# Adjacency load queued behind the fifth group of x, batch-one weights computed directly behind the exponential, and nine unread TensorE products added

**Profiler page.** One profiled execution on the slowest core, in us unless ns is written; L12 is line 12 of the kernel. 1 busy time (PEld: TensorE's weight loads), 2 busy tenths in 40 slices (PEclk: granted clock), 3 DMA queues, 4 the chain that ended last, 5 costly groups with the idle time before them and its releaser, 6 DMA issues.

```text
span 66.0 us, 1070 instructions; the slowest of 8 cores (62.9 to 66.0 us)
## 1 busy us (share of the span) xinstructions
PE 34.9 (53%) x290; PEld 20.7 (31%) x290; DVE 45.2 (68%) x211; ACT 40.7 (62%) x144; POOL 11.3 (17%) x32
## 2 busy tenths in 40 slices
PE   0001486837176249989963499999997800000000
PEld 0001275625153223963310235534553600000000
DVE  0099599999982999999999998006903298244820
ACT  2409789999993693989789960159704333890100
POOL 4239930000040000000120000028000000506000
PEclk9999999999999999999999955999999996555555
DMA  0899999999999999999997000000000000000040
GB/s 0 241 153 252 277 302 154 192 203 190 168 190 184 164 166 169 146 174 181 186 159 139 2 10 0 0 0 0 5 0 0 0 0 0 0 10 10 5 148 16
DMA packets 2889, 6.92 MB, mean 105 GB/s; under 512 B 320, under 2 KB 832, under 8 KB 2880
## 3 DMA queue, kind: packets, MB, share of 16 engines
q0 software_dynamic: 1152, 4.19, 39.1%
q1 hardware_dynamic: 1584, 2.49, 14.2%
q10 hardware_dynamic: 144, 0.13, 0.6%
HBM read 10.75 MB, written 0.26 MB: 167 GB/s over the span
## 4 chain that ended last, share of the span: by engine, by line
DVE 29%; DMA 25%; PE 23%; issue 8%; SPq 5%; POOL 3%; ACT 1%; POOLq 1%; DVEq 0%; ACTq 0%
DMA sb_xs<-x 25%; PE bank L803 17%; DVE sb_arena L561 8%; SPq L204 4%; DVE sb_arena L442 3%; DVE sb_z L423 2%; PE bank L895 2%; DVE sb_e L678 2%; POOL sb_invl L256 2%; PE bank L900 1%; PE bank L808 1%; DVE sb_res L718 1%; DVE sb_pairs L417 1%; POOL sb_nn L258 1%; DVE sb_zpairs L430 1%
## 5 line engine op out<-in xcount | busy, mean ns | idle before, releaser
L789 PE MATMUL bank<-sb_id,sb_arena 128*128 128x128 f16 x64 | 8.1, 310 | 9.3 <-DVE sb_arena L442 9.2
L803 PE MATMUL bank<-sb_arena 128*128 128x512 f16 x32 | 10.4, 453 | 1.1 <-DVE sb_arena L561 1.0
L561 DVE TENSOR_SCALAR sb_arena<-sb_raw,sb_whi 128x512 f16<-128x512 bf16 x32 | 10.3, 350 | 0.1
L417 DVE BATCH_NORM_STATS2 sb_pairs<-sb_xs 128x6 f32<-128x256 f32 x16 | 6.4, 420 | 5.4 <-DMA sb_xs<-x 5.4
L322 ACT ACTIVATE sb_zlo<-sb_arena,sb_delta 128x128 f16<-128x128 f16 x32 | 9.7, 386 | 0.0
L789 PEld LDWEIGHTS bank<-sb_id,sb_arena 128*128 128x128 f16 x64 | 6.4, 142 | 9.7 <-issue 6.3
L803 PE MATMUL bank<-sb_arena,sb_zlo 128*128 128x512 f16 x32 | 8.8, 411 | 0.3 <-DVE sb_zlo L566 0.3
L295 ACT ACTIVATE sb_arena<-sb_z 128x127 f32<-128x127 f32 x28 | 8.2, 293 | 0.0
L289 ACT ACTIVATE sb_zT<-bank 128x1024 f16<-128x1024 f16 x8 | 8.1, 1008 | 0.2 <-PE bank L789 0.2
L423 DVE TENSOR_SCALAR sb_z<-sb_xs,sb_pairs 128x128 f32<-128x128 f32 x32 | 7.8, 281 | 0.0
L283 ACT ACTIVATE sb_arena<-sb_z 128x512 f16<-128x512 f32 x8 | 5.0, 624 | 4.3 <-DVE sb_z L423 4.3
(11 more groups left out here) (131 smaller groups left out, 53.7 us busy)
## 6 DMA issues: line engine op xcount, KB each, us to landing
sb_raw<-adj POOLq DMA_DIRECT2D x8, 512.0 KB, 19.9
sb_xs<-x SPq DMA_DIRECT2D x7, 256.0 KB, 6.7
sb_w_all<-weights SPq DMA_DIRECT2D x1, 257.0 KB, 6.3
out<-sb_res SPq DMA_DIRECT2D x2, 128.0 KB, 2.3
sb_xs<-x ACTq DMA_DIRECT2D x1, 128.0 KB, 2.7
sb_xs<-x SPq DMA_DIRECT2D x1, 128.0 KB, 2.5
```

The source lines that it names most:

```text
L417: dve.bn_stats(pairs[:, k, :], pair(xs, k, 0)).then_inc(stats_ready, 1)
L561: dve.tensor_scalar(mask[:, t, :], raw[:, t, :], 0.0, whi[:, t:t + 1], ALU.is_gt, ALU.mult).then_inc(masks_ready, 1)
L789: last = pe.transpose(pZT[g % 2][:, n * P:(n + 1) * P], split[:, g * GT + k, half, :], id16[:, :])
L803: return pe.matmul(pAgg[:, :], features, edges, start=start, stop=stop)
```

**Timings so far.**

| what | value |
|---|---|
| time, median of 3 runs | 67.78 us (67.18 to 68.33) |
| profiled execution | 67.83 us, span of its slowest core 66.0 us |
| busy over the span | TensorE 34.9 us, weight loads 20.7, DVE 45.2, ACT 40.7, GpSimd 11.3 |
| DMA engines | 80% busy in 0 to 10 us, full from 10 to 35 us, 20% in 35 to 40 us, then near 0 |
| granted TensorE clock | 1.00 to 35 us, 0.79 in 35 to 40 us, 0.87 in 40 to 45 us, 1.00 in 45 to 50 us |
| last product of the aggregation | ends at 50.0 us; the epilogue takes the other 16 us |

**Task.**

```python
h = relu(layernorm(x))
logx = logmap0(h)                    # arccosh(h0) * h[1:] / |h[1:]|
Wx = logx[:, 1:] @ W_gcn             # a tangent vector, mapped to the hyperboloid and back
h_in = logmap0(proj(expmap0([0, Wx])))
hh = h_in @ W_att
e = hh @ a[:128] + (hh @ a[128:]).T
att = softmax(where(adj > 0, e, -9e15), axis=1)
emb = proj(elu(att @ hh))
out = x + expmap0(sigmoid(logmap0(emb)))
```

**Change tried.** The adjacency transfers are issued when x group 4 has landed, not group 1. In the batch's chain of column scalars the weight (`w`, `whi`) is computed ahead of the inverse `zhi[..., 0]`, `zlo[..., 0]`. `wsq` and its product `pWsq` move from behind the third high part to an earlier place on ACT and TensorE. ACT does `corrections(0)` and `squares(6)` earlier; the second batch's scalars are spread in another way between the masks; the mean's column and row are picked up apart and later. `fill(3)` stands at three places: 128x512 f16 products of a zero tile into a bank that nothing reads.

```diff
@@ -23,7 +23,7 @@
 WEIGHTS_AFTER = 2
 
 
-ADJ_AFTER = 1
+ADJ_AFTER = 4
 
 
 TERMS = 3
...
@@ -322,9 +324,15 @@
                     last = act.activation(zlo2[:, t, :], zhi[:, t, :], ACT.Copy, scale=delta[:, t:t + 1])
                 last.then_inc(scaled, 1)
 
-            def mean_row(turn):
+            def weights_squares():
+                act.wait_ge(w_in, 16)
+                act.activation(wsq_junk[:, :], wg_s[:, 1:1 + PROBES], ACT.Square, accum_out=wsq[:, :]).then_inc(wsq_ready, 1)
+
+            def mean_column(turn):
                 act.wait_ge(mean_made, turn + 1)
                 act.activation(mcol_junk[:, :], pMean, ACT.Copy, accum_out=mcol[:, :]).then_inc(mcol_ready, 1)
+
+            def mean_row(turn):
                 act.wait_ge(mW_made, turn + 1)
                 act.activation(mW[0][:, :], pMW, ACT.Copy).then_inc(mW_kept, 1)
 
...
@@ -344,30 +352,32 @@
             high(5)
             keep_zT(4)
             weights_of(0)
+            weights_squares()
             squares(5)
             high(6)
             keep_zT(5)
+            squares(6)
             high(7)
-            squares(6)
+            corrections(0)
             keep_zT(6)
             lengths(1)
             roots(1)
             keep_zT(7)
             logarithms(1)
-            corrections(0)
+            corrections(1)
             weights_of(1)
-            for g in range(1, SPLIT):
-                corrections(g)
-            act.wait_ge(w_in, 16)
-            act.activation(wsq_junk[:, :], wg_s[:, 1:1 + PROBES], ACT.Square, accum_out=wsq[:, :]).then_inc(wsq_ready, 1)
+            corrections(2)
+            corrections(3)
             for b in range(2):
                 act.wait_ge(probed, PARTS[b + 1])
                 act.activation(probe_sq[:, batch(b), :], pProbe[b][:, :, TERMS:COLS], ACT.Square).then_inc(
                     probe_squared, 1)
             corrections(4)
+            mean_column(0)
+            corrections(5)
+            corrections(6)
             mean_row(0)
-            for g in range(SPLIT + 1, GROUPS):
-                corrections(g)
+            corrections(7)
 
             def finish(turn):
                 act.wait_ge(summed, turn + 1)
...
@@ -535,17 +546,17 @@
                 chain.start(dve.tensor_scalar(iq[:, q], ic[:, q], IC_SCALE, None, ALU.mult))
                 yield
                 chain.end()
-
-                chain.start(dve.tensor_copy(zhi[:, q, 0], iq[:, q]))
-                yield
-                chain.end()
-                dve.tensor_tensor(zlo[:, q, 0], iq[:, q], zhi[:, q, 0], ALU.subtract).then_inc(iq_ready, 1)
-                yield
                 dve.wait_ge(p_ready, b + 1)
                 chain.start(dve.scalar_tensor_tensor(w[:, q], pp[:, q], W_SCALE, c[:, q], ALU.mult, ALU.mult))
                 yield
                 chain.end()
                 dve.tensor_copy(whi[:, q], w[:, q]).then_inc(w_ready, 1)
+                yield
+
+                chain.start(dve.tensor_copy(zhi[:, q, 0], iq[:, q]))
+                yield
+                chain.end()
+                dve.tensor_tensor(zlo[:, q, 0], iq[:, q], zhi[:, q, 0], ALU.subtract).then_inc(iq_ready, 1)
                 yield
                 dve.wait_ge(w_ready, b + 1)
                 dve.tensor_tensor(dw[:, q], w[:, q], whi[:, q], ALU.subtract)
...
@@ -635,15 +646,17 @@
             low(7)
             some(second, 1)
             run(squares(7), islice(second, 2))
-            run(masks_of(1))
-            run(masks_of(2), second)
-            run(masks_of(3), second, second)
+            run(masks_of(1), islice(second, 2))
+            run(masks_of(2), islice(second, 3))
+            run(masks_of(3), islice(second, 4))
+            some(second, 1)
             corrections(0)
+            some(second, 4)
+            run(masks_of(4), second)
             for _ in second:
                 pass
-            run(masks_of(4))
             corrections(1)
-            run(masks_of(5))
+            run(masks_of(5), checks)
             corrections(2)
             corrections(3)
             run(masks_of(6), checks)
...
@@ -799,6 +812,13 @@
                                          probe[:, :], start=(half == 0), stop=(half == 1))
                 last.then_inc(probed, 1)
 
+            def fill(n):
+
+                pe.wait_ge(spare_ready, 1)
+                pe.wait_ge(d_ready, 1)
+                for _ in range(n):
+                    pe.matmul(bank[7][:, :], id16[:, :], spare[:, :], start=True, stop=True)
+
             def neighbours(t, features, edges, start, stop):
                 return pe.matmul(pAgg[:, :], features, edges, start=start, stop=stop)
 
...
@@ -852,32 +872,35 @@
             maximum()
             probes(4)
             transposes(5)
+            pe.wait_ge(wsq_ready, 1)
+            pe.matmul(pWsq, ones[:, :], wsq[:, :], start=True, stop=True).then_inc(wsq_made, 1)
             high_part(0)
             pe.wait_ge(c_split, 1)
             for n in range(SPLIT):
                 sum_of_all(n)
             probes(5)
+            fill(3)
             transposes(6)
             transposes(7)
+            fill(3)
             probes(6)
             high_part(1)
             probes(7)
             high_part(2)
             high_part(3)
+            fill(3)
             low_part(0, 1)
-            pe.wait_ge(wsq_ready, 1)
-            pe.matmul(pWsq, ones[:, :], wsq[:, :], start=True, stop=True).then_inc(wsq_made, 1)
             high_part(4)
-            low_part(1, 2)
             pe.wait_ge(c_split, 2)
             for n in range(SPLIT, GROUPS):
                 last = sum_of_all(n)
             last.then_inc(mean_made, 1)
+            low_part(1, 2)
+            high_part(5)
             low_part(2, 3)
-            high_part(5)
-            mean_products(0)
             low_part(3, 4)
             high_part(6)
+            mean_products(0)
             low_part(4, 5)
             low_part(5, 6)
             high_part(7)
```

More of the change, by code:

```diff
@@ L106, in layer @@
         a2 = w_all[:, 4 * F:]
+        spare = sb("spare", [P, ROWS], f16)
         idf, id16, ones = sb("idf", [P, P]), sb("id16", [P, P], f16), sb("ones", [P, P])
@@ L152, in layer @@
         adj_in = [sem(f"adj_in{n}") for n in range(GROUPS)]
-        w_in, id_ready, power_set = sem("w_in"), sem("id_ready"), sem("power_set")
+        w_in, id_ready, power_set, spare_ready = (sem(n) for n in ("w_in", "id_ready", "power_set", "spare_ready"))
         wa2_made, wa2_ready, v_made, w2_made = sem("wa2_made"), sem("wa2_ready"), sem("v_made"), sem("w2_made")
@@ L229, in _ @@
             pool.memset(ones[:, :], 1.0).then_inc(id_ready, 1)
+            pool.memset(spare[:, :], 0.0).then_inc(spare_ready, 1)
             pool.memset(power[:, 0, :], 0.5)
@@ L403, in _ @@
                 act.activation(logit, logit, ACT.Exp).then_inc(gen_weights, 1)
+                mean_column(1)
                 mean_row(1)
```

**After the run.** Faster: a run takes 3.4% less time than it did.

The changed kernel takes 65.2 us (median of 4 runs, 64.92 to 65.36) against 67.58 us for the kernel before on the same chip (4 runs): ratio 0.966, 95% interval 0.956 to 0.975, so faster by about 2.4 us. Ratios here are taken over the fast runs alone, so a ratio can differ a little from the quotient of two medians. Its profiled execution took 65.09 us, with a span of 63.3 us on its slowest core. The changed kernel's lines are numbered higher: 417 is now 428, 561 is 572, 803 is 823, 789 is 802, and the fill is 820.

The account below looks back on a forecast made before the run. One line bounds the end: x landing, VectorE's weights and masks, TensorE's 64 products, epilogue at 50.0 us. 1.6 + 1.5 + 1.1 - 0.6 = 3.6 us, less 0.6 for slack: 67.8 - 3.0 = 64.8 us, range 63.0 to 66.6.

Parts of the forecast that it names:

- three gains: Terms of the sum: 1.6 us from x landing earlier, 1.5 from TensorE's pause, 1.1 from the lower clock behind it.
- The pause: TensorE stood 2.0 us for the weights' squares; with that product moved forward, high part 4 follows its masks, about 1.6 us.
- The lower clock behind the pause: TensorE after the pause: 8 products took 3.14 us against 1.75, costing 1.4 us; most goes without pause and with fills.
- the fills would be needed to hold the clock: TensorE: most of the lower clock's 1.4 us goes "without the pause, and with fills".
- x landing earlier: VectorE's mid-kernel waits for x, 2.1 us, go when x is ahead of adjacency; some 0.5 us is given back.
- ScalarE and the order of the masks: ScalarE's work ahead of the second batch's lengths, and masks of group 1 waiting for it, give back some 0.5 us.
- The fills: Nine unread products on TensorE cost about 0.22 us each, 2.0 us in all, perhaps 0.6 outside pauses.
- The DMA engines are full throughout, the last adjacency lands near 36 us either way: Adjacency transfers: not needed before the first mask near 24 us, so issuing them later does not move their end.
- The rival: Adjacency doesn't catch up, masks from group 4 wait until about 38 us, pause and lower clock return: 69.5 us; slower 0.05.
- thin slack: VectorE and ScalarE must feed masks and corrections at TensorE's pace with nearly no slack; 0.6 us taken off.

**Why the prediction was right in its size and wrong in one of its three gains.**

The main cause of the gain is that the weights' squares and the product that needs them were moved ahead. In the kernel before, ScalarE did the squares only after twelve corrections, and TensorE, whose instructions are carried out in the order in which this kernel writes them, stood 2.05 us in front of a product that only the guard needs, while the masks of group 4, which the next products read, were being made. Moved alone in the kernel before, that pair brought 67.16 us to 64.55 (ratio 0.958, 0.952 to 0.965); the whole change has 65.2 us against 67.58 (ratio 0.966, 0.956 to 0.975). The rest of the change adds nothing to that which the runs can show.

- **The pause, forecast at about 1.6 us (1.5 in the sum): right mechanism, close in size.** On the slowest core group 4's first product starts at 36.10 us instead of 37.53, 1.43 us sooner, with its first mask at the same time (35.21 and 35.28).
- **The lower clock behind the pause, forecast at most of 1.4 us (1.1 in the sum): right.** In the kernel before, TensorE's last stretch, from the weights' squares' product on, lasts 12.72 us on the slowest core, where the clock fell, and 11.29 us on a core where it held: 1.43 us. Of this the changed kernel gets 1.22: from group 4's first product to the last it takes 11.26 us instead of 12.48. That the pause lowers the clock was shown by filling it with nine unread products while the late squares stayed: the clock held at 1.00 on all eight cores between 35 and 45 us and the kernel took 66.04 us against 67.13 (ratio 0.983, 0.977 to 0.989). By these times the clock's share is 1.1 of the 2.6 us that moving the squares brings; on the slowest cores of the kernel before and the changed one it is 1.22 of 2.65. That the fills would be needed to hold the clock was wrong for the changed kernel: without any fill its granted clock reads 1.00 on all cores from 20 to 45 us. The Trainium skill, "TensorE: Matmul & The Clock Gate", section "Wait — 56ns, not 53.3ns?", puts 512-column products at 426.7 ns from start to start at 1.2 GHz and 215.7 ns at 2.4 GHz; the traces agree, with 0.43 us and 0.22 us.
- **x landing earlier, forecast at 2.1 us of waiting less 0.5 us, so 1.6 us: this step failed.** VectorE did lose its waits for x in mid-kernel, but group 4's first mask on the slowest core came at 35.21 against 35.28. Two things ate the gain. First, the step read the slowest core as if it were all of them: only two cores of the kernel before had the second batch's weights late (34.3 and 34.6 us, the others 33.0 to 33.6), and the time is that of the slowest core whatever slows it. Second, the changed kernel has a chain that x does not touch: sums, probe, first fill, transposes, ScalarE's copy, lengths; behind it VectorE waits 1.8 us for `y`, ScalarE's inverse lengths, where 0.5 was forecast for ScalarE and the order of the masks, and the second batch's weights came at 33.7 to 34.9 us on all eight cores, later than on most cores before. Without the fills the wait for `y` was 0.5 us, so the 0.5 was met and the other 1.3 us are the first fill, 1.28 us long. With the adjacency early again the changed kernel took 65.41 us (ratio 0.971, 0.965 to 0.977), and putting the adjacency later in the kernel that has only the squares moved left it where it was (64.33 us and ratio 0.959, against 64.55 us and 0.958).
- **The fills, forecast at 0.6 us outside pauses: a term too small.** Without them the changed kernel takes 64.08 us (ratio 0.950, 0.943 to 0.956), about 1.1 us less by the ratios; on the core that was the slowest of the changed kernel, group 4's masks then start 1.5 us sooner (33.69 against 35.21). The first three stand right ahead of the transposes on which the second batch hangs, and cost 0.43 us each, 1.28 us together, not the 0.22 us that was read from later products: TensorE was still at its half rate there. Taking out these three alone gave 64.10 us (ratio 0.958, 0.952 to 0.963).
- **"The DMA engines are full throughout, the last adjacency lands near 36 us either way": wrong.** Issue began at 10.16 us instead of 4.41, when x had almost drained; the engines' share in 10 to 15 us fell from 1.00 to 0.70 on the slowest core, and the transfers ended after 38 us, on two cores after 40. The rival, that masks would wait for adjacency and the kernel take 69.5 us, did not come about: on the slowest core the masks of group 4 start at 35.21, no later than before, and wait for no adjacency. But the wait is there on others: VectorE waited 0.8 and 1.4 us for adjacency on two cores of the changed kernel, and without the fills such a wait stands in the chain of the slowest core. The Trainium skill, "DMA: Bandwidth & Descriptors", section "Issuing engines are not separate DMA queues", says that transfers issued by the sync and gpsimd engines run on the same 16 DMA engines and interleave; the traces agree, in that with the adjacency early x's last group landed at 20.98 us on the slowest core, and with it held back the first 11 us moved 213 GB/s, 2.3 MB, as much as x and the weights have. What is gained for x is therefore taken from adjacency.

The total came out near the forecast (65.2 against 64.8 us) because pause and clock gave 2.65 us on the slowest core, where 1.5 + 1.1 had been summed for them; that part was understood. The rest is luck: of the 1.6 us for x, which did not come, 1.2 had been taken off again, 0.6 for the fills and 0.6 for thin slack.

What stays open: why the same pause lowered the clock on four cores and not on the other four; whether the other two fills cost anything (64.10 us and ratio 0.958 with them, 64.08 and 0.950 without, intervals overlapping); and what the new order of the second batch is worth by itself; it was not run alone. All of the change but its fills gave 0.950 (0.943 to 0.956), the moved squares alone 0.958 (0.952 to 0.965), which leaves the order and the transfers somewhere between nothing and about 1 us.

**What to carry to other kernels.**

Look in TensorE's order for a small product that waits for an engine's low-priority work: it holds up everything written behind it, and the pause can also cost the clock afterwards, here 1.43 us on the slowest core. Take away the pause before filling it, and put unread products only where TensorE truly waits and nothing on another engine hangs on what follows, priced at the rate that TensorE has at that place. And when a time is that of the slowest of several cores, look at every core before a wait of the slowest is taken for a gain.

**What the runs showed of the hardware.**

- The granted clock in the rows is not to be trusted ahead of its first change: it says 1.00 from 0 to 35 us in all traces, yet in the changed kernel three 512-column products at 26.41 us took 1.28 us (0.43 each) and eight 128-column transposes 0.87 us (0.109 each), which is the half rate. The next three fills, at 29.09, took 0.81 us, as at the full rate. The eight transposes between the two took 0.52 us (28.57 to 29.09). So TensorE rose from 1.2 to 2.4 GHz at about 28.6 to 29.1 us, in the first stretch in which it worked nearly without a gap, and the clock column does not show it. The Trainium skill, "TensorE: Matmul & The Clock Gate", section "Seeing it yourself", warns that clock events in a trace have been seen to be unreliable; by the durations above the trace agrees.
- A pause of 2.04 to 2.05 us on all eight cores lowered the clock on four of them, to 0.50 between 38 and 40 us, and left it on the other four, and filling it kept it on all eight. The kernel's cores so ended their last product between 47.1 and 50.0 us, and with the pause filled between 47.0 and 47.6.
